# An attention block's first pass: more maxima per pair of tiles, statistics turned one tile earlier, and one GpSimd wait left out

## The chip, the cores and the metric

The kernel runs on the 8 cores of one Trainium2 chip, the same program on each, one image of a batch of eight per core; the cores don't talk to one another. Its time is the device time of the slowest core in microseconds, the median of a few runs. Before the change it is 429.64 us (three runs, 429.37 to 429.78).

## What is computed

For each image `x` of 192 channels and 4096 pixels: a 1x1 convolution to queries, values and keys of 96 channels each, attention whose softmax runs over the queries, a 1x1 convolution back to 192 channels, and the input added.

```python
t = jnp.einsum('bchw,oc->bohw', x, Wt) + bt[None, :, None, None]
Q, V, K = t[:, :96], t[:, 96:192], t[:, 192:]            # each then [8, 96, 4096]
score = jnp.einsum('bcq,bck->bqk', Qf, Kf) / 96 ** 0.5
index = jax.nn.softmax(score, axis=1)                    # over the queries
out = jnp.einsum('bcq,bqk->bck', Vf, index)
out = jnp.einsum('bchw,oc->bohw', out, Wd) + bd
return out + x
```

## The kernel before

**Precision.** Queries, keys, values and exponentials are each held as a float16 high half and a float16 low half (the rest), scaled by powers of two that are worked out on the chip from bounds on `x` and the weights: the statistics. VectorE collects them in `stats` (the last part in `x_all_maximum`, L1037, once all of `x` is in), TensorE transposes them (`turn_stats`, L594), VectorE takes a maximum and spreads it on a diagonal, TensorE multiplies that by ones (`spread_stats`, L598), VectorE computes `to_half` (L1058) and the other scales, and ScalarE loads them and writes the first scaled halves, `k_hi` and `q_hi` (`tile_hi`, L834).

**Making the tiles.** `make_tile` (L553) makes one 96x512 tile of q, v or k with five matmuls (L567 to L586). TensorE's order of these tiles is written out by hand (L728 to L757): first k0, then q and v of chunks 0 to 5, then k1, `turn_stats`, k2, `spread_stats`, q6, v6, and then more tiles among the first maxima.

**The passes.** The keys are cut in 8 chunks of 512. One tile g is 128 queries by 512 keys; a pass p goes over the queries for one chunk. Chunk 0 is done in three passes of 8, 8 and 16 tiles (`PASSES`, g = 0 to 7, 8 to 15, 16 to 31), with query tiles as they come; chunks 1 to 7 are passes 3 to 9 of 32 tiles each. For a tile TensorE runs two correcting matmuls (`lo_scores`, L636 and L637) and one main matmul (`hi_scores`, L649), which also subtracts the column maximum through two extra rows of `k_hi`. ScalarE takes the exponential twice (`exponentials`, L890 and L898). The low half is the difference of the two: on VectorE (`lo_exponentials`, L1105), but for the 8 tiles of pass 0 on GpSimd (`pool_lo`, L456). TensorE then runs the 8 matmuls of `add_pv` (L674), two tiles behind the scores.

**The maxima.** Before a pass, the maximum of each key column over its queries must be known. `max_product` (L546) makes a 128x512 block of scores in one of two banks, `m_bank`; `take_max` (L991) reduces it on VectorE. A block waits until the block two before it has been reduced. I write (p, n) for block n of pass p: passes 0 and 1 have 8 blocks, pass 2 has 16, each later pass 32. When the last block of a pass is in, `join_max` (L996) and `split_max` (L1004, L1007) make two float16 rows, `max_rows`, and SyncE moves them into `k_hi` by two DMAs (`move_max_rows`, L371). The blocks are due at pairs of tiles: `MAX_AT` lists, for each even tile r of a pass, the blocks that belong to that pair, and `maxima_at` says which come after which step of it: one after each main score matmul, the rest behind the two `add_pv`. `early` holds the 52 blocks from (1, 4) to (3, 31), spread evenly over the 14 pairs from pass 0 to the tile 10 of pass 2: 3 or 4 a pair.

**Order on the engines.** Each engine runs its own list in order and waits on semaphores. VectorE's list in a pair is: block 0, low half of the even tile, blocks 1 and 2, low half of the odd tile, block 3 (in pass 0 without low halves). GpSimd's list in pass 0 (L465 to L482) is `copied_v_lo` of four value tiles and the low halves of tiles 0 to 7, each as ScalarE delivers; between tile 0 and tile 1 stands `pool.wait_ge(max_rows_done, 4)` (L473), which waits until `split_max(1)` is over on VectorE.

Of the kernel before, what the change touches and what calls it, by code (L numbers as in the profile page):

```python
# [31 lines left out]
def attention_conv_kernel(nc, x, x_parts, w_parts, wd, identity, out):  # L32
# [46 lines left out]
    BASE = [sum(end - first for _, first, end in PASSES[:p]) for p in range(len(PASSES) + 1)]  # L79
# [28 lines left out]

    EARLY_MAXES = 4
    AHEAD = 2
    MAX_AT = [{} for _ in PASSES]
    early = [(p, n) for p in range(1, FIRST) for n in range(BASE[p + 1] - BASE[p])] + [(FIRST, n) for n in range(MAXES)]
    early = early[EARLY_MAXES:]
    early_pairs = [(p, r) for p in range(FIRST) for r in range(0, BASE[p + 1] - BASE[p], 2)][:-AHEAD]
    for i, (p, r) in enumerate(early_pairs):
        MAX_AT[p][r] = early[i * len(early) // len(early_pairs):(i + 1) * len(early) // len(early_pairs)]
    for p in range(FIRST - 1, LAST_PASS - 1):
# [7 lines left out]
    def maxima_at(p, r):  # L127

        due = MAX_AT[p].get(r - r % 2, ())
        return due[r % 2:r % 2 + 1], due[2 + r % 2:3] if r % 2 == 0 else due[3:]  # L130


    POOL_LO = list(range(BASE[1]))
# [8 lines left out]
    with ctx:  # L142
# [6 lines left out]
        def sem(name):  # L149
            return ctx.enter_context(nc.semaphore(name))  # L150
# [102 lines left out]
        max_rows_done = sem("max_rows_done")  # L253
# [66 lines left out]
        def tile_bank(kind, i):  # L320
            name = f"{kind}{i}"
            if (kind, i) in RAW:
                return by_name[RAW_BANK[RAW.index((kind, i))]]
            return by_name[TILE_BANK[name]] if name in TILE_BANK else y_bank
# [22 lines left out]
        def wait_y_free(eng, kind, i):  # L347

            at = Y_USES.index((kind, i))
            if at == 0:  # L350
                eng.wait_ge(scale_step, 3)
            elif Y_USES[at - 1][0] == "v":
                eng.wait_ge(v_copy_done, Y_USES[at - 1][1] + 1)
            elif Y_USES[at - 1][0] == "f":
                eng.wait_ge(factor_done, 1)
            else:
                eng.wait_ge(tile_copied, QK.index(Y_USES[at - 1]) - FROM_PSUM + 1)
# [57 lines left out]
        def _(pool):  # L415
# [37 lines left out]
            def pool_lo(g):  # L453
                n = POOL_LO.index(g)
                pool.wait_ge(p_done, g + 1)
                nc.gpsimd.tensor_tensor(p_lo[:, g % P_RING, :], p_full[:, n % 2, :], p_hi[:, g % P_RING, :],  # L456
                                        ALU.subtract).then_inc(pool_lo_done, 1)
# [11 lines left out]
            copy_lo("q", 3)  # L469
            copied_v_lo(1)  # L470
            pool_lo(0)

            pool.wait_ge(max_rows_done, 4)  # L473
            pool_lo(1)
            pool_lo(2)
            copied_v_lo(2)
# [56 lines left out]
        def _(pe):  # L533
            def max_product(p, n):
                number = MAX_BASE[p] + n
                kt, qb = n % KT, PASSES[p][1] // KT + n // KT
                if p < FIRST and kt == 0:
                    pe.wait_ge(tile_hi_done, QK.index(("q", qb)) + 1)
                if p >= FIRST and n == 0:
                    pe.wait_ge(tile_hi_done, QK.index(("k", p - FIRST + 1)) + 1)  # L540
                if number < M_RING:
                    pe.wait_ge(raw_out, BY_BANK[number][-1] + 1)
                else:
                    pe.wait_ge(max_taken, number - M_RING + 1)
                k = k_hi[0:L, max_cols(p)].rearrange("l (p t) -> l t p", t=KT)
                nc.tensor.matmul(m_bank[number % M_RING][:, :], k[:, kt, :], q_hi[0:L, cols(qb)],  # L546
                                 start=True, stop=True).then_inc(max_made, 1)

            def multiply_ones(count):
                for _ in range(count):  # L550
                    nc.tensor.matmul(y_bank[:, 0:P], ones[:, :], ones[:, :], start=True, stop=True)

            def make_tile(kind, i, begin=0, end=5):  # L553

                s = slice(KINDS.index(kind) * L, (KINDS.index(kind) + 1) * L)
                first = (kind, i) == ("k", 0)
                o = tile_bank(kind, i)[0:L, :]
                if begin == 0:
                    if (kind, i) in RAW:
                        if RAW.index((kind, i)) in RAW_HEIR:  # L560
                            pe.wait_ge(raw_out, RAW_HEIR[RAW.index((kind, i))] + 1)
                    elif (kind, i) in Y_USES:
                        wait_y_free(pe, kind, i)
                    if first:
                        pe.wait_ge(w_hi_done, 1)
                    pe.wait_ge(x_hi_done, 2 * i + 1)
                    nc.tensor.matmul(o, wa_hi[:, s], x_hi[:, i, 0, :], start=True, stop=False)  # L567
                if begin <= 1 < end:
                    if first:
                        pe.wait_ge(w_lo_done, 1)  # L570
                    nc.tensor.matmul(o, wa_lo[:, s], x_hi[:, i, 0, :], start=False, stop=False)
                if begin <= 2 < end:
                    if first:
                        multiply_ones(WARM_BETWEEN)
                        pe.wait_ge(w_lo_done, 2)
                    pe.wait_ge(x_hi_done, 2 * i + 2)
                    nc.tensor.matmul(o, wb_mix[:, s], x_hi[:, i, 1, :], start=False, stop=False)
                if begin <= 3 < end:
                    if first:
                        pe.wait_ge(w_lo_done, 3)  # L580
                        pe.wait_ge(x_ones_set, 1)
                    pe.wait_ge(xb_lo_done, i + 1)
                    nc.tensor.matmul(o, wb_bias[:, s], x_lo[0:RB, i, 1, :], start=False, stop=False)
                if end == 5:
                    pe.wait_ge(xa_lo_done, i + 1)
                    nc.tensor.matmul(o, wa_hi[:, s], x_lo[:, i, 0, :], start=False, stop=True)\  # L586
                        .then_inc(raw_made if (kind, i) in RAW else tile_made, 1)

            def turn_stats():

                pe.wait_ge(ident_in, 16)
                pe.wait_ge(columns_set, 3)
                pe.wait_ge(stat_done, 3)
                nc.tensor.transpose(y_bank[:, 0:P], stats[:, :], ident[:, :]).then_inc(stat_turned, 1)  # L594

            def spread_stats():
                pe.wait_ge(scale_step, 2)
                nc.tensor.matmul(y_bank[:, P:P + 3], ones[:, :], stat_diag[:, :], start=True, stop=True)\  # L598
                    .then_inc(stat_spread, 1)
# [20 lines left out]
            def lo_scores(g):  # L620
                p = PASS_OF[g]
                c, first, _ = PASSES[p]
                t = first + g - BASE[p]
                if g >= S_RING:
                    wait_s_free(pe, g - S_RING)
                else:
                    pe.wait_ge(tile_lo_done, g + 1)
                if g == BASE[p]:
                    wait_qk(pe, "k", c)
                    if 1 <= p < FIRST:  # L630
                        pe.wait_ge(keys_again, 16 * (FIRST - 1))
                if c == 0 and t % KT == 0:
                    wait_qk(pe, "q", t // KT)
                q = slice(t * P, (t + 1) * P)
                dst = s_bank[g % S_RING][:, :]
                nc.tensor.matmul(dst, q_hi[0:L, q], k_lo[:, cols(c)], start=True, stop=False)  # L636
                nc.tensor.matmul(dst, q_lo[:, q], k_hi[0:L, pass_cols(p)], start=False, stop=False)  # L637
# [88 lines left out]
            pe.wait_ge(columns_set, 1)  # L726
            multiply_ones(WARM)
            for kind, i in (("k", 0), ("q", 0), ("v", 0), ("q", 1), ("v", 1), ("q", 2), ("v", 2), ("q", 3), ("v", 3),  # L728
                            ("q", 4), ("v", 4), ("q", 5), ("v", 5), ("k", 1)):
                make_tile(kind, i)  # L730
            turn_stats()
            make_tile("k", 2)
            spread_stats()
            make_tile("q", 6)
            make_tile("v", 6)
            turn_v(0)
# [21 lines left out]
            for g in range(LO_AHEAD):  # L758
                lo_scores(g)
            for n in range(2, EARLY_MAXES):  # L760
                max_product(1, n)

            for g0 in range(0, TILES, 2):
# [4 lines left out]
                for g in scored:  # L768
                    r = g - BASE[p]
# [21 lines left out]
                for g in (g0, g0 + 1):  # L791
                    if g >= LAG:
                        add_pv(g - LAG)
                    for of, n in maxima_at(p, g - BASE[p])[1]:
                        max_product(of, n)
# [190 lines left out]
        def _(dve):  # L986
# [158 lines left out]
            held_lo("q", 1)  # L1145
            for n in range(EARLY_MAXES):
                take_max(1, n)
# [85 lines left out]
```

## Time and profile before

| | us |
|---|---|
| median of three runs | 429.64 |
| profiled execution, its device time | 428.82 |
| its span, slowest core (core 3) | 427.3 |
| spans of the eight cores, 0 to 7 | 427.1, 425.8, 426.6, 427.3, 426.9, 425.9, 426.0, 426.7 |
| busy in that span: TensorE | 413.1 |
| VectorE | 365.8 |
| ScalarE | 318.9 |
| GpSimd | 64.4 |

The span goes from the first to the last instruction of a core; 1.5 us of the device time lie around it. The profile page gives totals over the whole span; the stages are told apart by the table of busy time in given stretches, by the timeline (instructions in order of time, with the idle time of the engine ahead of one and what ended it in square brackets) and by the list of waits. Matmuls overlap and their ends are modelled, so what a matmul costs is read from the distance of two starts.

### The profile page before, as it was taken

To read this page: it belongs to the slowest core of one execution; us is meant where nothing else is said; L and a number is where in the kernel's file an instruction comes from. 1 tells how busy PE (TensorE), PEld (TensorE's weight loads), DVE (VectorE), ACT (ScalarE), POOL (GpSimd) and SP (SyncE) were. 2 spreads that over 40 slices of the span, in tenths; PEclk is the share of its full clock that TensorE was granted. 3 is DMA by queue.
4 is the path that set the end of the run, shared out by engine and by line. 5 is a ranking of instruction groups with operands and counts; after the bars stand their busy time and mean duration, and the time that the engine had idled before them with its cause. 6 is when DMAs were issued, how large, how long until landed. Compare 5 with 4: busy or idle time off the path is not lost.

```text
span 427.3 us, 10639 instructions; the slowest of 8 cores (425.8 to 427.3 us)
## 1 busy us (share of the span) xinstructions
PE 413.1 (97%) x3368; PEld 272.6 (64%) x3368; DVE 365.8 (86%) x625; ACT 318.9 (75%) x619; POOL 64.4 (15%) x69
## 2 busy tenths in 40 slices
PE   8989898999999999999999999999999999999995
PEld 7654555556666666666666666666666666766664
DVE  5959779999878999899989998899889999966655
ACT  3867797769877777777777677768777777788893
POOL 6523664332311010000000010001000100000000
PEclk9999999999999999999999999999999999999998
DMA  7801000000000010002000110001000200020201
GB/s 187 250 5 30 28 2 3 0 2 3 2 2 0 22 57 2 2 2 75 2 2 3 37 38 2 3 21 55 2 2 2 75 2 1 2 50 27 76 0 38
DMA packets 9732, 11.87 MB, mean 28 GB/s; under 512 B 3646, under 2 KB 4752, under 8 KB 9680
## 3 DMA queue, kind: packets, MB, share of 16 engines
q1 hardware_dynamic: 9492, 11.01, 9.1%
q8 instruction: 30, 0.49, 0.5%
q10 hardware_dynamic: 188, 0.19, 0.2%
q14 instruction: 22, 0.18, 0.1%
HBM read 7.81 MB, written 3.15 MB: 26 GB/s over the span
## 4 chain that ended last, share of the span: by engine, by line
PE 85%; DVE 5%; issue 3%; SPq 2%; DMA 2%; ACT 1%; POOL 0%; DVEq 0%; ACTq 0%; POOLq 0%
PE acc_bank L674 29%; PE s_bank L649 12%; PE s_bank L636 12%; PE m_bank L546 12%; PE s_bank L637 12%; DVE part_max L991 3%; DMA x_stage<-x_parts 2%; SPq L365 2%; PE y_bank L724 1%; PE y_bank L722 1%; PE y_bank L723 1%; PE y_bank L710 1%; DVE p_lo L1105 1%; ACT p_hi L890 0%; PE acc_bank L567 0%
## 5 line engine op out<-in xcount | busy, mean ns | idle before, releaser
L890 ACT ACTIVATE p_hi<-s_bank 128x512 f16<-128x512 f32 x255 | 151.5, 594 | 84.6 <-PE s_bank L649 84.6
L1105 DVE TENSOR_TENSOR p_lo<-s_bank,p_hi 128x512 f16<-128x512 f32 x247 | 169.3, 685 | 38.0 <-ACT s_bank L898 36.1
L991 DVE TENSOR_REDUCE part_max<-m_bank 128x1 f32<-128x512 f32 x256 | 172.4, 681 | 7.5 <-PE m_bank L546 7.1
L898 ACT ACTIVATE s_bank<-s_bank 128x512 f32<-128x512 f32 x247 | 147.5, 597 | 0.0
L674 PE MATMUL acc_bank<-v_ops,p_hi 128*128 128x193 f16 x1024 | 146.9, 246 | 0.2
L674 PE MATMUL acc_bank<-v_ops,p_lo 128*128 128x97 f16 x1024 | 140.8, 207 | 1.4 <-POOL p_lo L456 1.3
L674 PEld LDWEIGHTS acc_bank<-v_ops,p_lo 128*128 128x128 f16 x1024 | 98.7, 97 | 17.9 <-issue 6.5
L674 PEld LDWEIGHTS acc_bank<-v_ops,p_hi 128*128 128x128 f16 x1024 | 100.0, 98 | 14.3 <-issue 1.2
L546 PE MATMUL m_bank<-q_hi,k_hi 96*128 96x512 f16 x256 | 97.2, 380 | 4.9 <-DVE part_max L991 4.1
L649 PE MATMUL s_bank<-k_hi,q_hi 98*128 98x512 f16 x255 | 97.0, 380 | 0.0
L636 PE MATMUL s_bank<-k_lo,q_hi 96*128 96x512 f16 x255 | 96.7, 379 | 0.0
L637 PE MATMUL s_bank<-k_hi,q_lo 96*128 96x512 f16 x255 | 96.2, 377 | 0.0
L546 PEld LDWEIGHTS m_bank<-q_hi,k_hi 96*128 96x128 f16 x256 | 28.9, 113 | 39.0 <-issue 14.0
L649 PEld LDWEIGHTS s_bank<-k_hi,q_hi 98*128 98x128 f16 x255 | 24.5, 96 | 30.6 <-issue 0.2
L516 POOL TENSOR_TENSOR acc_sb<-acc_sb 128x384 f32<-128x384 f32 x7 | 6.0, 856 | 236.1 <-DVE acc_sb L1080 195.4
L636 PEld LDWEIGHTS s_bank<-k_lo,q_hi 96*128 96x128 f16 x255 | 24.9, 98 | 16.0 <-issue 4.3
L637 PEld LDWEIGHTS s_bank<-k_hi,q_lo 96*128 96x128 f16 x255 | 24.9, 98 | 12.9
L827 ACT ACTIVATE x_hi<-x_stage 128x512 fp32r<-128x512 f32 x16 | 10.0, 630 | 6.0 <-DMA x_stage<-x_parts 5.7
L434 POOL TENSOR_TENSOR x_lo<-x_stage,x_hi 128x512 fp32r<-128x512 f32 x8 | 10.5, 1312 | 8.8 <-DVE x_lo L1032 7.7
L456 POOL TENSOR_TENSOR p_lo<-x_stage,p_hi 128x512 f16<-128x512 f32 x8 | 9.1, 1153 | 3.4 <-DVE max_rows L1007 2.0
L1019 DVE TENSOR_REDUCE x_part_max<-x_stage 128x1 f32<-128x1024 f32 x8 | 9.6, 1203 | 0.0
L1101 DVE TENSOR_TENSOR y_sb<-y_bank,y_sb 96x512 f32<-96x512 f32 x14 | 9.5, 682 | 0.1
(167 smaller groups left out, 269.5 us busy)
## 6 DMA issues: line engine op xcount, KB each, us to landing
x_stage<-x_parts SPq DMA_DIRECT2D x16, 256.0 KB, 7.9
y_sb<-x SPq DMA_DIRECT2D x8, 384.0 KB, 3.5
y<-y_sb SPq DMA_DIRECT2D x14, 192.0 KB, 2.2
y<-y_sb SPq DMA_DIRECT2D x4, 96.0 KB, 1.9
k_hi<-max_rows SPq DMA_DIRECT2D x20, 1.0 KB, 2.0
k_hi<-k_hi SPq DMA_DIRECT2D x2, 96.0 KB, 2.2
w_in<-w_parts ACTq DMA_DIRECT2D x1, 144.0 KB, 3.2
w_in<-w_parts SPq DMA_DIRECT2D x1, 144.0 KB, 3.4
```

What stands on the lines that cost most here:

```text
L434: nc.gpsimd.tensor_tensor(x_lo[:, j, 0, :], x_stage[:, j, 0, :], x_hi[:, j, 0, :], ALU.subtract)\
L546: nc.tensor.matmul(m_bank[number % M_RING][:, :], k[:, kt, :], q_hi[0:L, cols(qb)], start=True, stop=True).then_inc(max_made, 1)
L636: nc.tensor.matmul(dst, q_hi[0:L, q], k_lo[:, cols(c)], start=True, stop=False)
L637: nc.tensor.matmul(dst, q_lo[:, q], k_hi[0:L, pass_cols(p)], start=False, stop=False)
L649: nc.tensor.matmul(dst, q_hi[:, q], k_hi[:, pass_cols(p)], start=False, stop=True).then_inc(s_made, 1)
L674: last = nc.tensor.matmul(acc_bank[s // 2][:, a:a + width], parts[:, g % P_RING, k], v_ops[:, t, 0:width], start=(starts and s % 2 == 0 an ...
L827: nc.scalar.activation(x_hi[:, j, part, :], x_stage[:, j, part, :], ACT.Copy).then_inc(x_hi_done, 1)
L890: nc.scalar.activation(p_hi[:, g % P_RING, :], s, ACT.Exp, bias=P_SHIFT, scale=exp_scale)
L898: nc.scalar.activation(full, s, ACT.Exp, bias=P_SHIFT, scale=exp_scale).then_inc(p_done, 1)
L991: nc.vector.tensor_reduce(part_max[:, kt, qb:qb + 1], m_bank[number % M_RING][:, :], axis=AX.X, op=ALU.max).then_inc(max_taken, 1)
L1019: nc.vector.tensor_reduce(x_part_max[:, j:j + 1], x_stage[:, j, :, :], axis=AX.XY, op=ALU.max, apply_absolute_value=True).then_inc(x_max_d ...
L1105: nc.vector.tensor_tensor(p_lo[:, g % P_RING, :], s_bank[g % S_RING][:, :], p_hi[:, g % P_RING, :], ALU.subtract).then_inc(p_lo_done, 1)
```

## The change

Three edits:

1. The blocks that are due in pass 0 are no longer 3, 4, 4, 3 for its four pairs but 3, 5, 6, 6 (`FIRST_RATES`). The 32 that are left go evenly over the ten pairs of passes 1 and 2 that had 38: 3 or 4 a pair. `maxima_at` puts the blocks past the second in two groups, behind the first and behind the second `add_pv`.
2. `turn_stats` stands ahead of k1, and `spread_stats` ahead of k2, in TensorE's list.
3. GpSimd's `wait_ge(max_rows_done, 4)` ahead of `pool_lo(1)` goes.

```diff
+    FIRST_RATES = (3, 5, 6, 6)
     ...
     early_pairs = [(p, r) for p in range(FIRST) for r in range(0, BASE[p + 1] - BASE[p], 2)][:-AHEAD]
+    for pair, rate in enumerate(FIRST_RATES):
+        MAX_AT[0][2 * pair] = early[:rate]
+        early = early[rate:]
+    early_pairs = early_pairs[BASE[1] // 2:]
     for i, (p, r) in enumerate(early_pairs):
         MAX_AT[p][r] = early[i * len(early) // len(early_pairs):(i + 1) * len(early) // len(early_pairs)]
 ...
         due = MAX_AT[p].get(r - r % 2, ())
-        return due[r % 2:r % 2 + 1], due[2 + r % 2:3] if r % 2 == 0 else due[3:]
+        half = (len(due) + 3) // 2
+        return due[r % 2:r % 2 + 1], due[2:half] if r % 2 == 0 else due[max(half, 2):]
 ...
             pool_lo(0)
-
-            pool.wait_ge(max_rows_done, 4)
             pool_lo(1)
 ...
-                            ("q", 4), ("v", 4), ("q", 5), ("v", 5), ("k", 1)):
+                            ("q", 4), ("v", 4), ("q", 5), ("v", 5)):
                 make_tile(kind, i)
             turn_stats()
+            make_tile("k", 1)
+            spread_stats()
             make_tile("k", 2)
-            spread_stats()
             make_tile("q", 6)
```

## Rows read from the trace of the kernel before

**Rows 1.** Busy time by stretch, core 3: PE, PEld, DVE, ACT, POOL (instructions), clock, DMA, GB/s

```profile
66.00:88.00 22.00, 21.29 (x183) 13.31 (x184) 21.41 (x36) 16.16 (x34) 8.62 (x9) 1.00 0.01 2
```

**Rows 2.** Timeline, core 3: tile 0's and tile 28's main score matmul; three neighbours in pass 0

```profile
42.48 0.38 PE L649 MATMUL s_bank<-k_hi,q_hi 98*128 98x512 f16 x1
...
52.55 0.38 PE L636 MATMUL s_bank<-k_lo,q_hi 96*128 96x512 f16 x1
...
53.20 0.38 PE L546 MATMUL m_bank<-q_hi,k_hi 96*128 96x512 f16 x1
...
95.38 0.38 PE L649 MATMUL s_bank<-k_hi,q_hi 98*128 98x512 f16 x1
```

**Rows 3.** Chain that ended last, pieces in order of time: start, us, what

```profile
51.25 0.51 PE acc_bank L674 x8
...
53.58 0.33 PE y_bank L607 x4
...
85.39 0.48 PE y_bank L616 x16
```

**Rows 4.** Timeline, core 3, a reduction and the block that takes its bank

```profile
59.03 1.28 DVE L991 TENSOR_REDUCE part_max<-m_bank 128x1 f32<-128x512 f32 x2
...
59.85 0.38 PE L546 MATMUL m_bank<-q_hi,k_hi 96*128 96x512 f16 x1 [0.41 <-DVE part_max L991]
```

**Rows 5.** Timeline, core 3: x_all_maximum, k1's first matmul, turn_stats, first two maxima

```profile
25.32 0.16 DVE L1037 TENSOR_REDUCE stats<-x_part_max 128x1 f32<-128x8 f32 x1
...
26.04 0.39 PE L567 MATMUL acc_bank<-x_hi,wa_hi 128*96 128x512 f32 x1
...
27.20 0.27 PE L594 MATMUL y_bank<-ident,stats 128*128 128x128 f32 x1
...
32.11 0.60 PE L546 MATMUL m_bank<-q_hi,k_hi 96*128 96x512 f16 x2 [0.62 <-ACT q_hi L834]
...
32.60 0.69 DVE L991 TENSOR_REDUCE part_max<-m_bank 128x1 f32<-128x512 f32 x1 [2.29 <-PE m_bank L546]
```

**Rows 6.** Timeline, core 4, the same place: k1's first matmul, x_all_maximum, turn_stats

```profile
25.52 0.39 PE L567 MATMUL acc_bank<-x_hi,wa_hi 128*96 128x512 f32 x1
...
26.34 0.16 DVE L1037 TENSOR_REDUCE stats<-x_part_max 128x1 f32<-128x8 f32 x1
...
26.67 0.28 PE L594 MATMUL y_bank<-ident,stats 128*128 128x128 f32 x1
```

**Rows 7.** Span and granted clock by core: core 4

```profile
core 4: 426.9 us, clock 1.000
```

**Rows 8.** Timeline, core 3, pass 0 around GpSimd's wait

```profile
44.92 0.59 ACT L898 ACTIVATE x_stage<-s_bank 128x512 f32<-128x512 f32 x1
...
45.88 0.61 ACT L898 ACTIVATE x_stage<-s_bank 128x512 f32<-128x512 f32 x1
...
46.69 0.17 DVE L1004 TENSOR_SCALAR max_rows<-neg_max 128x4 f16<-128x4 f32 x1 [0.17 <-DVE neg_max L996]
...
46.97 0.16 DVE L1007 SCALAR_TENSOR_TENSOR max_rows<-neg_max,max_rows 128x4 f16<-128x4 f32 x1
...
47.34 2.27 POOL L456 TENSOR_TENSOR p_lo<-x_stage,p_hi 128x512 f16<-128x512 f32 x2 [2.00 <-DVE max_rows L1007]
...
48.63 0.20 PE L674 MATMUL acc_bank<-v_ops,p_lo 128*128 128x97 f16 x1 [1.27 <-POOL p_lo L456]
```

**Rows 9.** Timeline, core 3, GpSimd beside VectorE at 12 and 64 us

```profile
11.53 0.68 DVE L1032 TENSOR_TENSOR x_lo<-x_stage,x_hi 64x512 fp32r<-64x512 f32 x1
...
12.36 1.29 POOL L434 TENSOR_TENSOR x_lo<-x_stage,x_hi 128x512 fp32r<-128x512 f32 x1 [4.29 <-DVE x_lo L1032]
...
13.26 0.93 DVE L1032 TENSOR_TENSOR x_lo<-x_stage,x_hi 64x512 fp32r<-64x512 f32 x1
...
63.69 1.16 POOL L444 TENSOR_TENSOR q_lo<-x_stage,q_hi 96x512 f16<-96x512 f32 x1
...
64.23 0.64 DVE L1004 TENSOR_SCALAR max_rows<-neg_max 128x4 f16<-128x4 f32 x1 [0.18 <-DVE neg_max L996]
```

## The prediction

> **What bounds the kernel now.** I read the page's chain first (TensorE 85% of it), then the busy time by stretch, then the timeline where TensorE stands. From 66 to 88 us VectorE is busy 21.41 us of 22 in 36 instructions, 0.60 us each, and TensorE looks just as busy [rows 1]; its standing hides in the modelled ends, so I read it from starts. Between tile 0's main score matmul (42.48) and tile 28's (95.38) lie 52.9 us [rows 2]. The work in it: 28 tiles of three score matmuls and 52 blocks of maxima, 136 matmuls at (53.20 - 52.55) / 3 = 0.217 [rows 2], 29.5; 26 tiles of `add_pv` at 0.51, 13.3; six `turn_v` at 0.33, 2.0; `first_drop` 0.5 [rows 3]. Sum 45.3, so TensorE stands about 7.6 us there: 1.0 in pass 0's first pair, where VectorE is behind; 1.4 at 48.63, where tile 1's low half comes late from GpSimd (the row shows 1.27 idle, the tail of the matmul before hides the rest) [rows 8]; 5.2 in passes 1 and 2, mostly a block that waits for its bank, as at 59.85 [rows 4]. There VectorE has 4 blocks and 2 low halves a pair, 6 x 0.60 = 3.6, TensorE 10 x 0.217 + 2 x 0.51 = 3.2. In pass 0, with the low halves on GpSimd, VectorE has time over. What lies behind is rigid: from `turn_stats` to the end is 427.3 - 27.20 = 400.1 us on core 3 and 426.9 - 26.67 = 400.2 on core 4 [rows 5 to 7], so a microsecond won by tile 28 arrives at the end.
>
> **Part 1, the maxima.** Six blocks move from passes 1 and 2 into pass 0. The 52 blocks up to tile 28 stay 52, so TensorE's 45.3 us are the same; only its standing changes. I follow the new order from block to block with two distances: a block's reduction starts 0.48 us after its matmul (32.11 to 32.60, rounded) [rows 5], and the bank is TensorE's again 0.82 after the reduction starts (59.03 to 59.85) [rows 4]. So two blocks in one bank are at least 1.3 us apart. Pair 0 stays as it is: 1.0. In pair 1 two blocks now come directly behind one another, and the second needs the bank of (2, 0), which VectorE reduces only after `split_max(1)`: by the old times that reduction starts at 47.08, 0.1 behind the start of L1007, and its bank is free at 47.90; TensorE is there at 47.20, where the 1.4 us ahead of 48.63 begin [rows 8]: 0.7 standing. In pairs 2 and 3 the second block of each of four such twins comes 0.95 us after the one whose bank it takes (two blocks and one `add_pv`: 0.43 + 0.51), so it stands 0.37: 1.5 in all. In pass 1 VectorE has 5 x 0.60 = 3.0 a pair against TensorE's 9 x 0.217 + 1.02 = 3.0 (3.3 with a `turn_v`): balanced. The walk finds standing where VectorE has more than that. In pass 1 it has the split for pass 2 just ahead (0.9 with the join) and the copy of pass 0's sums (0.5) behind (3, 2): (3, 3) is reduced that much later, and (3, 5), which takes its bank, stands 0.5, the block before it 0.1: 0.6. In pass 2 the first pair still has 4 blocks and the second begins with the copy of pass 1's sums (0.5): 0.3 and 0.6, 0.9 together. Behind that I find nothing, as VectorE is no more than one instruction behind and gains 0.2 in each pair with a `turn_v` or `first_drop`. Together 1.0 + 0.7 + 1.5 + 0.6 + 0.9 = 4.7.
>
> **Part 2, GpSimd's wait.** Without it `pool_lo(1)` starts when ScalarE is done, 44.92 + 0.59 and 0.15 on (a handover; the rows' own, from L1007's end at 47.13 to GpSimd's start, is 0.21), at 45.66, not 47.34, and ends at 46.81; tile 1's `add_pv` is ready before TensorE gets there, so the 1.4 us are gone (they are not in the 4.7). But the statement also kept GpSimd quiet while VectorE splits the maxima, at 46.69 and 46.97 [rows 8]. At 64.23 the same statement L1004 took 0.64 instead of 0.17, and its end, 64.87, is GpSimd's end, 63.69 + 1.16 = 64.85; L1032, which reads two SBUF tiles, takes 0.68 beside an idle GpSimd and 0.93 where it starts during 12.36 to 13.65 [rows 9]. So both kinds wait for a running GpSimd instruction. In the new order `pool_lo(1)` runs 45.66 to 46.81 and `pool_lo(2)`, ready at 45.88 + 0.61 + 0.15 = 46.64, directly behind it, some 1.13 us a piece [rows 8]. L1004 comes just as the first leaves its port (the rows show VectorE let in some 0.14 ahead of the recorded end), gets in, and L1007, two SBUF operands, at 46.97 finds `pool_lo(2)` running until 47.8: 0.85 us late. Bounds: 0, if such a small instruction slips in; 1.7, if L1004 loses against `pool_lo(2)` and L1007 then as long again against `copied_v_lo(2)`, which is ready behind it. I take 0.85, the case that the times of the rows give. TensorE waits for (2, 0) just then, so all of it is added to the standing: 4.7 + 0.85 = 5.5. The split for pass 2 falls behind `pool_lo(7)`, where GpSimd is free. The same port in the Trainium skill, page "SBUF — State Buffer", section "SBUF: two separate sides": the pair that VectorE and GpSimd share is an exclusive lock, held for the whole instruction, against VectorE's two-port modes and its instructions with two SBUF inputs. That speaks against this edit; the trace's 0.64 and 0.93 agree, and by the rule alone, whole instruction for whole instruction, the wait could be 1.15 where I take 0.85, and the time 427.7 instead of 427.4.
>
> Parts 1 and 2: 7.6 - 5.5 = 2.1, with rounding on the walk 2.2 us won.
>
> **Part 3, the statistics.** On core 3 they are in at 25.5 and `turn_stats` stands behind k1 until 27.20 [rows 5]. Ahead of k1 it runs at 26.04, and the scales come 1.16 earlier. TensorE's list up to the first maximum is as long as before, so of that only the standing ahead of it goes: 0.62 shown, 0.78 by starts. But on core 4 k1 starts at 25.52 and `x_all_maximum` begins only at 26.34, so that `turn_stats` at 26.67 hardly waits [rows 6]. There the new order puts TensorE's wait ahead of k1: about 1.1 us stand, `turn_stats` comes no earlier, and k1's 1.16 now lie behind it; the gap of about 0.78 ahead of the first maximum takes most, 0.35 is left over. Six of the eight cores are like core 4 (`turn_stats` from 25.57 to 26.67), two like core 3. The slowest core is then core 4, 426.9 + 0.35 = 427.25 against 427.3: nothing won. `spread_stats` ahead of k2 finds VectorE done by then.
>
> **Sum.** On the profiled execution 428.82 - 2.2 = 426.6; that execution lies 0.8 under the median, so on the median 429.64 - 2.2 = 427.4. 0.2%, 0.86 us, is about what a measurement can tell from no change here.
>
> **The rivals.** (a) The port costs nothing, L1004 and L1007 slip between two low halves: 0.85 more, 426.5. For it: they are 128x4. Against: L1004 of the same size waited at 64.23. (b) The port is lost twice, 1.7 instead of 0.85: 428.3. It decides from some 0.1 us: L1004 arrives at 46.69, the port comes free near 46.67. (c) The statistics pay on the slowest core, if in most runs one core like core 3 is far behind the others: 0.78 more, 426.6. Against: the other kind is 0.4 behind only. (d) The change doesn't do what it says: VectorE goes a whole reduction behind in pass 0 and the twins are served one after another, each second block 1.3 - 0.22 = 1.08 behind its fellow instead of 0.37: 4 x 0.71 = 2.8 given back, 430.2, no difference; with the port lost twice as well 431.1, slower. For it: two banks only, and 5 or 6 blocks of 0.6 in pairs of some 3.7. Against: pairs 2 and 3 bring TensorE 12 x 0.217 + 1.02 = 3.6, what VectorE needs, so it isn't driven further behind. It decides from a second block that waits over 0.9.
>
> **Chances.** Forecast 0.45 (own range 426.6 to 428.2), (a) 0.20, (b) 0.12, (c) 0.08, (d) 0.15. (d) gives 0.09 of no difference and 0.06 slower; 0.03 of (b) falls short of 0.2%. So faster 0.82, same 0.12, slower 0.06. The range leaves out (d) and the far ends: 425.8 ((a) with (c) in part) to 429.0 ((b) and 0.7 more standing).
>
> **What would show it.** L1007 (or L1004) in the first 47 us recorded with some 0.9 instead of 0.16, and its end at a GpSimd end; no wait on `p_lo` ahead of tile 1's `add_pv`; five blocks in pass 0 that wait on VectorE, four by some 0.4; passes 1 and 2 almost without; `turn_stats` straight behind v5 on cores like core 3, but with TensorE standing some 1 us on the others. From tile 0 to tile 28 some 50.7 us instead of 52.9. Wrong I am if that stretch is over 52 or the twins stand a whole reduction.

## The result, and the profile after

The changed kernel takes 427.48 us (median of six runs, 427.07 to 427.82) against 429.61 for the kernel before, measured beside it: ratio 0.9955, 95% interval 0.9943 to 0.9967, 2.1 us won. Measured again later beside the kernel before (e10), it won 1.85, ratio 0.9956 (0.9943 to 0.9969). The forecast was 427.4 and 2.2. That the time came out so near it is in part luck: the stretch that the forecast reckons with won 1.63, not 2.2. Three of the runs below had one execution that took 20 to 70 us longer; all medians here leave it out.

Lines of the code have moved by 4 to 6: the main score matmul is L653 now, the blocks of maxima L550, `take_max` L996, `split_max` L1009 and L1012, `turn_stats` L598, GpSimd's low halves L462.

The slowest core of the profiled execution is core 0. First its main score matmuls of tiles 0, 8, 16 and 28, from the timeline (start, duration):

```profile
43.09 0.38 PE L653 MATMUL s_bank<-k_hi,q_hi 98*128 98x512 f16 x1
...
60.01 0.38 PE L653 MATMUL s_bank<-k_hi,q_hi 98*128 98x512 f16 x1
...
73.14 0.38 PE L653 MATMUL s_bank<-k_hi,q_hi 98*128 98x512 f16 x1
...
94.36 0.38 PE L653 MATMUL s_bank<-k_hi,q_hi 98*128 98x512 f16 x1
```

From tile 0 to tile 28 it is 51.27 us instead of 52.9 [rows 2], 1.63 less. These stretches are the same on all cores to 0.03 us, so the stretches of a single profile compare kernels here more finely than the times do:

| us | turn_stats to first maximum | tile 0 to 8 | 8 to 16 | 16 to 28 | 0 to 28 |
|---|---|---|---|---|---|
| before | 4.90 to 5.07 | 13.80 | 16.38 | 22.72 | 52.90 |
| changed | 5.42 to 5.60 | 16.92 | 13.13 | 21.22 | 51.27 |

Behind tile 28 both kernels take 331.7 to 332.3 us to the end. The list of waits of TensorE from 42 to 95 us has one line left: the 1.3 us ahead of tile 1's `add_pv` are gone, and only the blocks of maxima wait, for VectorE (total in us, times, longest):

```profile
PE m_bank L550 <- DVE part_max L996: 3.9, 10, 1.3
```

**The port.** This is the forecast's word; what the traces show is an instruction of VectorE that is held until one of GpSimd ends. The timeline of core 0 behind the first pair, VectorE, GpSimd and two rows of TensorE:

```profile
46.27 2.27 POOL L462 TENSOR_TENSOR p_lo<-x_stage,p_hi 128x512 f16<-128x512 f32 x2 [0.33 <-ACT x_stage L903]
...
47.30 0.17 DVE L1009 TENSOR_SCALAR max_rows<-neg_max 128x4 f16<-128x4 f32 x1 [0.17 <-DVE neg_max L1001]
...
47.58 0.98 DVE L1012 SCALAR_TENSOR_TENSOR max_rows<-neg_max,max_rows 128x4 f16<-128x4 f32 x1
47.59 0.38 PE L550 MATMUL m_bank<-q_hi,k_hi 96*128 96x512 f16 x1
...
48.48 1.28 DVE L996 TENSOR_REDUCE part_max<-m_bank 128x1 f32<-128x512 f32 x2
...
49.31 0.38 PE L550 MATMUL m_bank<-q_hi,k_hi 96*128 96x512 f16 x1 [1.33 <-DVE part_max L996]
```

`pool_lo(1)` and `pool_lo(2)` run back to back from 46.27 to 48.54. L1009 slips in near the end of the first; L1012 takes 0.98 instead of 0.16 [rows 8] and ends at 48.56, with GpSimd. The reduction behind it starts at 48.48 and TensorE's block, which needs its bank, starts at 49.31, 0.83 later. The forecast had 0.85 for the hold; it is 0.98 - 0.16 = 0.82.

**The twins** (two blocks directly behind one another). TensorE's waits in pairs 2 and 3 of pass 0, from the timeline of core 0:

```profile
53.09 0.38 PE L550 MATMUL m_bank<-q_hi,k_hi 96*128 96x512 f16 x1 [0.22 <-DVE part_max L996]
54.42 0.38 PE L550 MATMUL m_bank<-q_hi,k_hi 96*128 96x512 f16 x1 [0.22 <-DVE part_max L996]
57.81 0.38 PE L550 MATMUL m_bank<-q_hi,k_hi 96*128 96x512 f16 x1 [0.22 <-DVE part_max L996]
59.13 0.38 PE L550 MATMUL m_bank<-q_hi,k_hi 96*128 96x512 f16 x1 [0.22 <-DVE part_max L996]
```

Four, each the second of its twin, 0.22 shown and 0.16 under the tail of the matmul before: 0.38 by starts, where the forecast had 0.37.

**Pass 2.** Core 0: TensorE's two waits there that the timeline shows, an instruction of VectorE ahead of the second, and VectorE's line in the list of waits from 73 to 94 us:

```profile
78.58 0.38 PE L550 MATMUL m_bank<-q_hi,k_hi 96*128 96x512 f16 x1 [0.36 <-DVE part_max L996]
...
93.70 0.38 PE L550 MATMUL m_bank<-q_hi,k_hi 96*128 96x512 f16 x1 [0.31 <-DVE part_max L996]
```

```profile
89.28 0.69 DVE L1110 TENSOR_TENSOR p_lo<-s_bank,p_hi 128x512 f16<-128x512 f32 x1 [0.33 <-ACT s_bank L903]
```

```profile
DVE p_lo L1110 <- ACT s_bank L903: 0.9, 3, 0.3
```

The first stands where the forecast had one. The second, in the last pair before tile 28, which has four blocks again, it had not found: VectorE came into that pair with no lead, since in the pair before it had itself waited 0.33 for ScalarE's exponential.

**The statistics.** Core 1, `x_all_maximum`, `turn_stats` and the first maxima, and then the last two on core 0:

```profile
25.64 0.16 DVE L1042 TENSOR_REDUCE stats<-x_part_max 128x1 f32<-128x8 f32 x1
...
25.95 0.30 PE L598 MATMUL y_bank<-ident,stats 128*128 128x128 f32 x1 [0.94 <-DVE stats L1042]
...
31.54 0.59 PE L550 MATMUL m_bank<-q_hi,k_hi 96*128 96x512 f16 x2
```

```profile
27.31 0.27 PE L598 MATMUL y_bank<-ident,stats 128*128 128x128 f32 x1
...
32.73 0.59 PE L550 MATMUL m_bank<-q_hi,k_hi 96*128 96x512 f16 x2
```

On core 1 TensorE stands 0.94 us (1.1 by starts) for the statistics and then needs 5.59 to the first maximum, which no longer waits for `q_hi`, as it did in [rows 5]: TensorE's own list, with k1 and k2 behind the turn, sets the pace now. Core 0, whose tiles came late, doesn't wait for the statistics.

Over the timed runs the cores show what that does. Core spans, medians over the runs of a kernel (46 runs of the kernel before; 11 of the changed one, six of the first measurement and five of e10):

| us | slowest core | median core | slowest over median core |
|---|---|---|---|
| before | 428.2 | 426.7 | 1.55 |
| changed | 426.1 | 425.35 | 0.80 |

The median core won 1.35, the slowest 2.1. The last column parts the kernels by where `turn_stats` stands: it is 0.5 to 1.1 in every set of runs that has the turn ahead of k1 (the changed kernel twice, e1, e2, e4, e9), and 1.3 to 1.7 in those that have it behind (the kernel before three times, e3); with the turn inside k1 (e5 to e8) it is 0.8 to 1.45. That fits a late core which no longer adds k1 to its delay, while the others pay half a microsecond.

### The profile page after: what moved, and what is told of

It reads as the page before. It is cut to its first block, busy times and chain, and to the rows that moved or that the text cites. A ratio compares the mean times of both kernels' runs of the same rounds, so it can differ in the third digit from the quotient of the medians.

```text
span 426.1 us, 10638 instructions; the slowest of 8 cores (424.8 to 426.1 us)
## 1 busy us (share of the span) xinstructions
PE 412.3 (97%) x3368; PEld 272.8 (64%) x3368; DVE 365.5 (86%) x625; ACT 318.6 (75%) x619; POOL 64.4 (15%) x69
## 4 chain that ended last, share of the span: by engine, by line
PE 85%; DVE 5%; issue 3%; DMA 3%; SPq 3%; ACT 1%; DVEq 0%; ACTq 0%
PE acc_bank L678 29%; PE s_bank L640 12%; PE s_bank L653 12%; PE s_bank L641 12%; PE m_bank L550 12%; DVE part_max L996 4%; DMA x_stage<-x_parts 3%; SPq L371 2%; PE y_bank L728 1%; PE y_bank L727 1%; PE y_bank L726 1%; PE y_bank L714 1%; DVE p_lo L1110 1%; PE y_bank L611 0%; PE acc_bank L571 0%
## 5 line engine op out<-in xcount | busy, mean ns | idle before, releaser
L996 DVE TENSOR_REDUCE part_max<-m_bank 128x1 f32<-128x512 f32 x256 | 172.8, 682 | 6.2 <-PE m_bank L550 5.7
L550 PE MATMUL m_bank<-q_hi,k_hi 96*128 96x512 f16 x256 | 97.2, 380 | 4.6 <-DVE part_max L996 4.4
L653 PE MATMUL s_bank<-k_hi,q_hi 98*128 98x512 f16 x255 | 97.0, 380 | 0.0
L550 PEld LDWEIGHTS m_bank<-q_hi,k_hi 96*128 96x128 f16 x256 | 28.8, 113 | 38.2 <-issue 13.0
L653 PEld LDWEIGHTS s_bank<-k_hi,q_hi 98*128 98x128 f16 x255 | 24.4, 96 | 30.6 <-issue 0.2
L462 POOL TENSOR_TENSOR p_lo<-x_stage,p_hi 128x512 f16<-128x512 f32 x8 | 9.2, 1154 | 3.7 <-ACT x_stage L903 3.6
```

The costliest lines, as they stand in the source:

```text
L653: nc.tensor.matmul(dst, q_hi[:, q], k_hi[:, pass_cols(p)], start=False, stop=True).then_inc(s_made, 1)
L996: nc.vector.tensor_reduce(part_max[:, kt, qb:qb + 1], m_bank[number % M_RING][:, :], axis=AX.X, op=ALU.max).then_inc(max_taken, 1)
```

## The experiments

The theory: the new rates win, since passes 1 and 2 were held by VectorE; GpSimd's wait, once gone, is replaced by a wait of VectorE for GpSimd; the new place of `turn_stats` shifts time between cores. Each rival stands in the expectation. The runs come in three groups, each from one chip with the kernel before beside it: e1 to e4 (before: 429.75), e5 to e7 (429.95) and e8 to e10 (429.67). Ratios are to the kernel before of the same group; each edit is shown against the changed kernel, unless another is named.

### e1: the wait kept

```diff
             pool_lo(0)
+            pool.wait_ge(max_rows_done, 4)
             pool_lo(1)
             pool_lo(2)
```

> The changed kernel with GpSimd's wait for max_rows kept ahead of pool_lo(1). Theory (the port): without pool_lo(2) beside it the second split statement takes 0.16 us again instead of 0.98, block (2, 2) comes 0.8 earlier; pool_lo(1) then runs some 1.7 later and tile 1's add_pv waits for it instead, but only until about 0.3 before the point where the block let it go in the changed kernel. So 0.3 faster than the changed kernel, 427.2 us; the edit by itself costs 0.3 beside the new rates. Rival (the wait was a plain loss of 1.4 us for add_pv, and the 0.98 has another cause): 1.0 to 1.4 slower than the changed kernel, 428.5 to 428.9.

427.21 us, ratio 0.9941 (0.9926 to 0.9956); tile 0 to tile 8 16.65 instead of 16.92. The timeline of core 4 where the split is:

```profile
47.38 0.16 DVE L1013 SCALAR_TENSOR_TENSOR max_rows<-neg_max,max_rows 128x4 f16<-128x4 f32 x1
...
47.75 2.27 POOL L462 TENSOR_TENSOR p_lo<-x_stage,p_hi 128x512 f16<-128x512 f32 x2 [1.99 <-DVE max_rows L1013]
...
48.32 0.38 PE L551 MATMUL m_bank<-q_hi,k_hi 96*128 96x512 f16 x1 [0.55 <-DVE part_max L997]
...
49.05 0.20 PE L679 MATMUL acc_bank<-v_ops,p_lo 128*128 128x97 f16 x1 [0.34 <-POOL p_lo L462]
```

The second statement of the split is short again, the block waits 0.55 instead of 1.33, and `add_pv` then waits 0.34 for GpSimd. With the new rates, leaving the wait out costs 0.28 us from tile 0 to tile 28. The time, 0.3 lower, says the same but can't tell it apart by itself.

### e2 and e9: the wait one tile later

```diff
             pool_lo(0)
             pool_lo(1)
+            pool.wait_ge(max_rows_done, 4)
             pool_lo(2)
```

> The changed kernel with the wait put between pool_lo(1) and pool_lo(2). Theory (the port): pool_lo(1) runs before the split and is in time for add_pv, pool_lo(2) behind it, so the second split statement takes 0.16 and neither the block nor add_pv is late: 0.8 faster than the changed kernel, 426.7 us, and TensorE's 1.33 us of idle time at the block behind the split falls to about 0.5. Rival (the 0.98 has another cause than pool_lo(2)): the statement stays near 0.98 and the time at 427.5.

426.66 us, 0.9929 (0.9912 to 0.9946). Timeline of core 6:

```profile
46.02 1.15 POOL L462 TENSOR_TENSOR p_lo<-x_stage,p_hi 128x512 f16<-128x512 f32 x1 [0.33 <-ACT x_stage L904]
...
47.33 0.16 DVE L1013 SCALAR_TENSOR_TENSOR max_rows<-neg_max,max_rows 128x4 f16<-128x4 f32 x1
...
47.70 1.16 POOL L462 TENSOR_TENSOR p_lo<-x_stage,p_hi 128x512 f16<-128x512 f32 x1 [0.53 <-DVE max_rows L1013]
...
48.27 0.38 PE L551 MATMUL m_bank<-q_hi,k_hi 96*128 96x512 f16 x1 [0.54 <-DVE part_max L997]
...
48.49 0.21 PE L679 MATMUL acc_bank<-v_ops,p_lo 128*128 128x97 f16 x1
```

`pool_lo(1)` is done before the split and `pool_lo(2)` comes behind it. `add_pv` is in time, and the block has only the wait for its bank left, 0.54 (0.71 by starts, forecast 0.7): tile 0 to tile 8 takes 16.14, 0.78 less. So the 0.98 is `pool_lo(2)`'s doing, and nothing else about that instruction.

> The kernel of e2 once more, beside e8 and the changed kernel on one chip. Theory: its tile 0 to tile 28 is 50.48 us against the changed kernel's 51.27, all of it arrives, so 0.8 faster than the changed kernel in this call and 0.3 slower than e8 on the median core; the slowest core adds some 0.3 of scatter. Rival (its 426.8 was a good chip): within 0.3 of the changed kernel.

427.16 us, 0.9939 (0.9927 to 0.9951), 0.66 under the changed kernel of the same group and 0.74 over e8; the median cores are 424.7, 425.35 and 423.95. So the 0.8 of the expectation came out a little smaller, and the 0.3 to e8 on the median core was 0.7. The stretch is 50.49 again. The 0.5 between e2 and e9 lies in the late cores (the median cores are 424.6 and 424.7): in the profile of e9 core 4 alone, with `turn_stats` at 27.62, sets the time.

### e3: the statistics in their old place

```diff
-                            ("q", 4), ("v", 4), ("q", 5), ("v", 5)):
+                            ("q", 4), ("v", 4), ("q", 5), ("v", 5), ("k", 1)):
                 make_tile(kind, i)
             turn_stats()
-            make_tile("k", 1)
-            spread_stats()
             make_tile("k", 2)
+            spread_stats()
```

> The changed kernel with turn_stats behind k1 and spread_stats behind k2, as before. Theory (most cores have their statistics no earlier than the end of k1, so the new place only makes TensorE stand ahead of k1): on such cores from turn_stats to the first maximum 5.05 instead of 5.59 us, 0.5 faster; on a core whose v5 tile is late, 0.6 to 0.8 slower; on the slowest core in the median no difference, 427.0 to 427.9. Rival (the scales are earlier on the slowest core and the whole list behind them too): 0.8 slower, 428.3.

427.78 us, 0.9957 (0.9941 to 0.9973), against 0.9955 and 0.9956 for the changed kernel: no difference. But the cores differ as in the kernel before: median core 424.8, 0.6 better than the changed kernel's, slowest 426.2 where the changed kernel has, in other groups, 425.95 in its first six runs and 426.3 in e10, the two 1.45 apart instead of 0.80. Its profile shows a late core, core 3, of 426.6 us; VectorE's and TensorE's timeline there, and then VectorE's on core 2:

```profile
26.18 0.16 DVE L1041 TENSOR_REDUCE stats<-x_part_max 128x1 f32<-128x8 f32 x1
...
28.29 0.27 PE L598 MATMUL y_bank<-ident,stats 128*128 128x128 f32 x1
...
33.20 0.59 PE L550 MATMUL m_bank<-q_hi,k_hi 96*128 96x512 f16 x2 [0.63 <-ACT q_hi L838]
```

```profile
25.56 0.16 DVE L1041 TENSOR_REDUCE stats<-x_part_max 128x1 f32<-128x8 f32 x1
```

On core 3 the statistics were in at 26.3, 0.6 after core 2's, but the turn stood behind k1 until 28.29. So both sides of the forecast's step are there, a late core that would gain and others that lose, and the edit is worth nothing that the time can tell: 0.6 us lost on the median core, between 0.25 won and 0.1 lost on the slowest.

### e4: the old rates

```diff
-    for pair, rate in enumerate(FIRST_RATES):
-        MAX_AT[0][2 * pair] = early[:rate]
-        early = early[rate:]
-    early_pairs = early_pairs[BASE[1] // 2:]
```

> The changed kernel with the old spread of the blocks (3, 4, 4, 3 in pass 0, then 3 or 4 a pair); the other two edits stay. Theory (passes 1 and 2 are held by VectorE, pass 0 has room): the stretch from tile 8 to tile 28 goes back from 34.35 to about 39.1 us, that from tile 0 to tile 8 from 16.92 to about 13.4, so 1.3 to 1.9 slower than the changed kernel, 428.8 to 429.4. Rival (the rates only move the standing from one pass to another): 427.3 to 427.7.

428.97 us, 0.9976 (0.9964 to 0.9988): 1.5 slower than the changed kernel. Tile 0 to 8 is 13.38, 8 to 28 39.10 and the whole 52.47, so the rates are worth 1.2 of the 1.63 us where the wait is gone and, by e1, 1.9 where it is kept (52.90 to 50.99). Leaving out the wait, with the old rates, is worth 0.43 (52.90 to 52.47), not 1.4. Timeline of core 3:

```profile
48.00 0.98 DVE L1008 SCALAR_TENSOR_TENSOR max_rows<-neg_max,max_rows 128x4 f16<-128x4 f32 x1
...
49.73 0.38 PE L546 MATMUL m_bank<-q_hi,k_hi 96*128 96x512 f16 x1 [0.83 <-DVE part_max L992]
```

The same 0.98, and the block behind it waits 0.83: most of the 1.4 was given back to VectorE's hold with the old rates too.

### e5, e6 and e8: turn_stats inside k1, then spread_stats inside k2

```diff
+            make_tile("k", 1, 0, 2)
             turn_stats()
-            make_tile("k", 1)
+            make_tile("k", 1, 2, 5)
             spread_stats()
             make_tile("k", 2)
```

> The changed kernel with turn_stats in the middle of k1, behind its second matmul of five. Theory (the way from turn_stats to the first maximum has two lengths, 5.05 us through VectorE and ScalarE and, in the changed kernel, 5.59 through TensorE's own list with all of k1 behind): 0.7 us of k1 ahead of the turn bring the list to 5.05 without making the turn later on most cores, so 5.0 to 5.1 instead of 5.59; the median core's span falls by 0.5 to 424.8, and the slowest core, whose list was the bound, by 0.2 to 0.5: 427.0 to 427.3. Rival (the 0.54 comes from later copies on ScalarE or the later spread_stats): 5.4 to 5.6 stay, 427.5.

427.53 us, 0.9950 (0.9933 to 0.9967): no better than the changed kernel. From the turn to the first maximum it is 5.41 to 5.44, within the 5.4 to 5.6 of the rival, which had named the later `spread_stats` as one of two reasons: the theory failed. TensorE's timeline of core 5:

```profile
26.06 0.30 PE L598 MATMUL y_bank<-ident,stats 128*128 128x128 f32 x1 [0.49 <-DVE stats L1043]
...
27.24 0.36 PE L602 MATMUL y_bank<-stat_diag,ones 128*128 128x3 f32 x2
...
31.48 0.59 PE L550 MATMUL m_bank<-q_hi,k_hi 96*128 96x512 f16 x2
```

`spread_stats` comes 1.18 behind the turn, when VectorE has its diagonal; the turn and three matmuls of k1 cover 0.9 of it, and TensorE stood the rest, 0.3. I had costed the wait ahead of k1 and overlooked the one ahead of k2. e6 is the same with the wait of e2.

> The same with GpSimd's wait between pool_lo(1) and pool_lo(2). Theory: the two parts don't touch one another, so the sum of both, 0.5 on the median core against the kernel with the later wait alone (424.1 instead of 424.6) and 0.2 to 0.5 on the slowest: 426.2 to 426.5 us. Rival (what is won ahead of the first maximum is lost at a wait in pass 0): 426.7.

427.31 us, 0.9940 (0.9924 to 0.9957), not the 426.2 to 426.5 expected; median core 424.55, not 424.1; 5.39 to 5.44 from turn to first maximum. Half of the expectation failed with e5's; from tile 0 to tile 28 it is 50.49, so the two edits don't touch one another. Then, with `spread_stats` covered as well (e8, its edit against e6):

```diff
             make_tile("k", 1, 2, 5)
+            make_tile("k", 2, 0, 2)
             spread_stats()
-            make_tile("k", 2)
+            make_tile("k", 2, 2, 5)
```

> The kernel of e6 with spread_stats behind the second matmul of k2 instead of ahead of k2. Theory (what held e5 and e6 at 5.43 us was TensorE's idle 0.3 ahead of spread_stats, which comes 1.18 after the turn at the earliest while 0.9 of k1 lay between): with 0.47 of k2 ahead of it that idle time goes, turn_stats to first maximum takes 5.05 to 5.15, the median core 0.3 less than in e6, 424.2 to 424.3. Rival (a further wait on ScalarE's copies holds the list): 5.4 stays.

426.42 us, 0.9923 (0.9910 to 0.9936), the best of all, 1.4 under the changed kernel of the same group (427.82). TensorE's timeline of core 1, the slowest of its profile:

```profile
27.40 0.30 PE L599 MATMUL y_bank<-ident,stats 128*128 128x128 f32 x1
...
28.75 0.28 PE L603 MATMUL y_bank<-stat_diag,ones 128*128 128x3 f32 x2
...
32.42 0.59 PE L551 MATMUL m_bank<-q_hi,k_hi 96*128 96x512 f16 x2
```

From turn to first maximum it is 5.02 to 5.06 on the eight cores, as expected; the median core is 423.95, 0.6 under e6's where 0.3 was expected, and 1.4 under the changed kernel's. TensorE's idle time ahead of `spread_stats` was what held e5 and e6.

### e7: the kernel of e6 with fewer blocks in pass 0

```diff
-    FIRST_RATES = (3, 5, 6, 6)
+    FIRST_RATES = (3, 5, 5, 5)
```

> The same again with 3, 5, 5, 5 blocks in pass 0 and 34 behind it instead of 3, 5, 6, 6 and 32. Theory (two blocks in a bank are 1.3 us apart, so each second block of a twin stands 0.38): pairs 2 and 3 lose one twin each, tile 0 to tile 8 falls from 16.14 by 2 x (0.22 + 0.38) = 1.2 to 14.9; the two blocks make two more pairs of four behind, 0.22 and 0.3 to 0.7 of standing each, so 8 to 28 rises by 1.0 to 1.8: together 0.2 faster to 0.6 slower than 3, 5, 6, 6. Rival (VectorE's 0.6 a block paces pass 0, not the banks): the first stretch falls by 0.4 only, its pairs take 3.6 as TensorE's own work does.

427.41 us, 0.9948 (0.9933 to 0.9962), as e6 by the time; by the stretches tile 0 to 8 15.10 instead of 16.13, 8 to 28 36.16 instead of 34.35: 0.8 slower together. Pass 0 gave back 1.03 for its two twins, near the 1.2 of the banks and far from the rival's 0.4. The two blocks cost 1.8 behind, the upper end of the expectation, but not in equal parts: tile 8 to 16 takes 14.66 instead of 13.13, tile 16 to 28 21.50 instead of 21.22. So the fourth block in pass 2 costs little more than its own 0.22. In pass 1 two things changed at once: its third pair has a fourth block, and (2, 14) and (2, 15) now fall into its first pair, so that the split for pass 2 runs inside pass 1. Timeline of core 0:

```profile
60.84 0.17 DVE L1011 TENSOR_SCALAR max_rows<-neg_max 128x4 f16<-128x4 f32 x1 [0.18 <-DVE neg_max L1003]
...
62.06 0.38 PE L551 MATMUL m_bank<-q_hi,k_hi 96*128 96x512 f16 x1 [0.43 <-DVE part_max L998]
```

The pair with that block (tiles 10 and 11) takes 4.51 instead of 3.56, the pair with the fourth block 3.80 instead of 3.30. By the trace, then, most of the price is the later split; no run parts the two.

### e10: the changed kernel again

> The changed kernel once more, beside the other two. Theory: 427.5 us as before, 0.8 over e9 and 0.8 to 1.2 over e8, and 2.1 to 2.4 under the kernel before; the cores' spans lie close together (the slowest 0.7 over the median core, against 1.6 before). Rival (2.1 was a favourable draw of the landing times): under 1.5 of gain.

427.82 us, 0.9956; 1.85 under the kernel before, which is below the expected 2.1 to 2.4 and above the rival's 1.5; 0.66 over e9 and 1.4 over e8, where 0.8 and 0.8 to 1.2 were expected. The slowest core is 0.85 over the median core, 1.3 in the kernel before beside it.

## Why the prediction was right, and where it wasn't

**Part 1, the maxima: right in kind; one term mis-sized, and the work counted a little too high.** Between the two main score matmuls of [rows 2] lie 82 score matmuls, not 84: the correcting matmuls of tiles 0 and 1 stand ahead of tile 0's main one, and only tile 28's come in for them. TensorE's work is thus 44.9 us, not 45.3, the same in both kernels; it stood 8.0 us before and stands 51.27 - 44.9 = 6.4 now, where the forecast had 7.6 and 5.5. By stretches: up to tile 8 the work is 12.8 and 4.1 stand, forecast 4.05 with the port. Pass 1 works 12.55 and stands 0.58, forecast 0.6. Pass 2 up to tile 28 works 19.4 and stands 1.8, forecast 0.9. The step that failed is the one that found nothing behind the second pair of pass 2: "VectorE is no more than one instruction behind and gains 0.2 in each pair". It doesn't gain, it waits for ScalarE's exponentials (0.9 in three waits), and the last four-block pair stands 0.6 on top; half of the other 0.3 is in the first two pairs, 1.05 instead of 0.9. The runs show the size. The reason is read from the trace only, and has a rival: by the forecast's own count VectorE needs 3.6 us for a pair with four blocks and TensorE 3.2, so that some 0.4 of the 0.6 may belong to the four blocks, lead or no lead.

**Part 2, the port: right, and shown.** 0.82 against 0.85, on L1012 and not L1009, as the times of the rows gave it; e2 takes it away by moving one wait. Rivals (a) and (b), a free port and a port lost twice, fall: all profiles with `pool_lo(2)` ahead of the split have 0.97 to 1.00 on exactly this statement, on all eight cores, the others 0.16 or 0.17. The forecast counted the 1.4 us of tile 1 as gone and the port as 0.85 beside 0.7 of bank; what it didn't say is that with the new rates the edit as a whole loses (0.28, e1).

**Part 3, the statistics: the mechanism right, the price on most cores too small, the slowest core open.** An early core paid 0.54 by turn to first maximum, and the median core 0.6 by span (e3), not 0.35: by TensorE's starts, the tile that comes in between, k2, takes 1.23 where the forecast had 1.16, and 0.1 more stands ahead of v6; the gap of 0.79 goes off that. The slowest core came out between 0.25 better and 0.1 worse than with the old place (e3), so the forecast's "nothing won" stands within what can be told. Its ground was thin, though: before, the slowest core is 1.55 over the median core in most runs, and in the one profile that I had it was less than 1. The late core of rival (c) is there, but its 0.78 on the time is not. Which cores are late I read from one execution; it changes from run to run.

**The sum.** From tile 0 to tile 28 the kernel won 1.63 instead of 2.2: pass 2 stands 0.9 more than summed, and the two matmuls too many hide half of that, since the standing before was read 0.4 too low. The times won 2.1 and 1.85. The rest, 0.5 and 0.2, is in no term of the forecast's sum; it lies in how late the slowest core starts, and no run parts the statistics' share of it from the scatter. So the number was met partly by luck. Rival (d), twins served one after another, fell: they stand 0.38, not 1.08.

**The version that beats both kernels** keeps the new rates, puts the wait between `pool_lo(1)` and `pool_lo(2)`, and takes `turn_stats` into k1 and `spread_stats` into k2 (e8): 0.9923 against the kernel before.

## What to carry to other kernels

A wait that looks like pure loss may be what keeps a second engine from holding up a third: before it goes, look at what the released engine will run beside, and whether a place one instruction later serves both. Where a core's late start is added to whatever stands in line, the time is set by the tail of the cores, so judge such an edit by the spread of the spans over several runs and not by the slowest core of one profile. An engine with a little spare time per step may not catch up if it waits for a third one in the same steps (here 0.2 to 0.3 us in three pairs); count that wait before spending the spare time.

## What was not expected of the hardware

A 128x4 instruction of VectorE was held 0.82 us by a 128x512 instruction of GpSimd, five times its own 0.16, and a tensor-with-scalar one (L1009) got in some 0.1 before the end of the GpSimd instruction ahead (47.30, where 46.27 and the 1.15 that one such instruction takes in e2 make 47.42; an estimate, as the two are recorded as one piece). Beside that, stretches of some 50 us repeat to 0.03 us on all eight cores, while the statistics' arrival differs by more than 1 us between cores of one run.
